# Decoder layer: the last four heads in units of two heads by eight batches, a new order of the tail, and a float32 output product

### Which function is being tuned?

```python
def _L0_attn_ref(x, W_Q, W_K, W_V, W_O):
    q = jnp.einsum('bsd,hed->bhse', x, W_Q)
    k = jnp.einsum('bsd,hed->bhse', x, W_K)
    v = jnp.einsum('bsd,hed->bhse', x, W_V)
    scores = jnp.einsum('bhse,bhme->bhsm', q, k) * scale
    scores = jnp.where(causal, jnp.float32(-1000000000.0), scores)
    pattern = jax.nn.softmax(scores, axis=-1)
    z = jnp.einsum('bhsm,bhme->bhse', pattern, v)
    return jnp.einsum('bhse,hde->bsd', z, W_O)
...
def _L0_xattn_ref(q, latent_kv, Wq, Wkv_expand, Wout):
    qp = q @ Wq.T
    k, v = jnp.split(latent_kv @ Wkv_expand.T, 2, axis=-1)
...
    attn = jax.nn.softmax(scores, axis=-1)
    out = jnp.einsum('bhqk,bhkd->bhqd', attn, vh)
    return out.transpose(0, 2, 1, 3).reshape(b, sq, H) @ Wout.T
...
def _L0_ffn_ref(x, U, V, W1, b1, W2, b2):
    h = jax.nn.relu(jnp.einsum('bsd,de->bse', x, W1) + b1)
    alpha = jax.nn.softmax(jnp.einsum('bse,ek->bsk', h, W2) + b2, axis=-1)
    vx = jnp.einsum('krd,bsd->bskr', V, x)
    uvx = jnp.einsum('kdr,bskr->bskd', U, vx)
    return jnp.einsum('bsk,bskd->bsd', alpha, uvx)
...
x = _layernorm(x + _L0_attn_ref(...))
x = _layernorm(x + _L0_xattn_ref(x, ctx_512, ...))
x = _layernorm(x + _L0_ffn_ref(x, ...))
```

### What does the change do?

- The last group of four heads goes in four units of two heads by eight batches: first both pairs of heads over batches 0 to 7, then over 8 to 15. Its output projection goes by pairs of heads; its parts are now two, one, two and two tiles, so the first two parts (384 tokens) need only the first eight batches.
- The rest of the program has a new hand-written order on every engine: norm, queries and cross attention of the first tokens stand between the units of the last group, and the experts' layer is shuffled too. For this, banks and buffers are assigned anew, the cross attention's query weights have buffers of their own and come early, and the loops over the groups end one group sooner, with the last one written out.
- The output product of cross attention is a plain float32 one: one matmul instead of three a term, with z2 and its weights not split.
- The probabilities of cross attention are transposed for each batch by itself: sixteen transposes of 56 rows instead of eight of 120 rows a pair.
- Two more parts of the first norm are normalized on ScalarE instead of VectorE.

The diff, cut to its core:

```diff
+        qkT = sb("qkT", [P, 2, N])
+        qT, kT = qkT[:, 0, :], qkT[:, 1, :]
         v = sb("v", [P, PAIRS, G * E])
-        prob = sb("prob", [P, 8, SLOT])
-        probn = sb("probn", [P, 8, SLOT])
+        probs = sb("probs", [P, 2, 8, SLOT])
+        prob, probn = probs[:, 0, :, :], probs[:, 1, :, :]
...
-        z2 = [halves(t, 0) for t in (z_h, z_l)]
+        z2 = qkT
...
-        q2 = flat(v)[:, 0:GP * N].rearrange("p (g n) -> p g n", g=GP)
-        p2 = [raw[:, i, :].rearrange("p (h m) -> p h m", m=SLOT) for i in (Q_, K_, O_)]
-        pT2 = [flat(t)[:, at:at + HP * ROWS].rearrange("p (h n) -> p h n", h=HP)
-               for t, at in ((raw, V_ * W), (xraw, 0))]
+        x1_low = [t[:, V_, 0:KD * LOW].rearrange("p (k n) -> p k n", k=KD) for t in (w_h, w_l)]
+        q2 = flat(xraw).rearrange("p (g n) -> p g n", g=GP)
+        p2 = [raw[:, Q_, :].rearrange("p (h m) -> p h m", m=SLOT), probs[:].rearrange("p a b m -> p (a b) m"),
+              ctx_raw[:, 0:XH, :]]
+        pT2 = [flat(v)[:, at:at + 2 * HP * S].rearrange("p (r h m) -> p r h m", r=2, m=S) for at in (0, 2 * HP * S)]
         avT = [[flat(t)[:, i * 512:(i + 1) * 512].rearrange("p (c n) -> p c n", c=KR) for i in range(2)]
                for t in (xt_h, xt_l)]
-        wq2 = [t[:, Q_, :].rearrange("p (k n) -> p k n", k=KD) for t in (w_h, w_l)]
-        wout = [t[:, K_, :].rearrange("p (k n) -> p k n", k=KD)[:, :, 0:D] for t in (w_h, w_l)]
+        wout = raw[:, K_, :].rearrange("p (k n) -> p k n", k=KD)[:, :, 0:D]
...
+        def part_tiles(j):
+
+            return (range(0, 2), range(2, 3), range(3, 5), range(5, 7))[j]
...
-            with pool.Fori(1, NG) as g:
+            with pool.Fori(1, NG - 1) as g:
                 group(g)
+            last = (NG - 1) * G
             for m in (Q_, K_):
-                split_lo(m, qk_cols(m, G - 1), (NG + 1) * G)
+                pool.wait_ge(qk_ready, last * 4)
+                split_lo(m, qk_cols(m, G - 1), NG * G)
+            norm(last)
+            pool.wait_ge(wq_hi, 1)
+            pool.tensor_tensor(wq_l[:], wq_raw, wq_h[:].bitcast(F32), ALU.subtract).then_inc(wq_lo, 1)
+            pool.wait_ge(w_lo[Q_], NG * G)
+            pool.memset(p2[0][:, :, S:SLOT], 0.0).then_inc(p2_zeroed, 1)
+            for h in range(2):
+                split_lo(O_, half(O_, h), (NG - 1) * 2 + h + 1)
+            norm(last + 1)
+            norm(last + 2)
...
+            inverse_deviation(2)
+            norm2(0)
+            inverse_deviation(3)
+            norm2(1)
+            norm2(2)
+            split_lo(K_, w1_cols, NG * G + 1)
+            norm2(3)
+            norm2(4)
             split_lo(O_, half(O_, 0), NG * 2 + 1)
+            inverse_deviation(4)
+            split_lo(V_, half(V_, 0), NG * 2 + 1)
+            split_lo(V_, half(V_, 1), NG * 2 + 2)
...
-                act.wait_ge(t2_ready, p + 1)
-                if p >= 2:
-                    act.wait_ge(z2_ready, p - 1)
-                act.copy(pT2[p % 2][0:ROWS, :, :],
-                         b_st[0:ROWS, :, :].rearrange("p a (h n) -> p (a h) n", n=P)[:, :, 0:ROWS]
-                         ).then_inc(t2_evac, 1)
-
-            def evac_z2_hi(p):
+                act.wait_ge(t2_ready, 2 * p + 2)
+                act.wait_ge(*((z2_ready, p - 1) if p >= 2 else (z_ready, NH * 2)))
+                act.copy(pT2[p % 2][0:ROWS, :, :, :],
+                         b_st[0:ROWS, :, 0:HP * S].rearrange("p r (h m) -> p r h m", m=S)).then_inc(t2_evac, 1)
+
+            def evac_z2(p):
                 act.wait_ge(z2_ready, p + 1)
-                act.copy(z2[0][:, :, p * 2 * S:(p + 1) * 2 * S], z2_bank).then_inc(z2_hi, 1)
+                act.copy(z2[:, :, p * 2 * S:(p + 1) * 2 * S], z2_bank).then_inc(z2_evac, 1)
...
-            def evac_z2_lo(p):
-                dve.wait_ge(z2_hi, p + 1)
-                cols = slice(p * 2 * S, (p + 1) * 2 * S)
-                dve.tensor_tensor(z2[1][:, :, cols], z2_bank, z2[0][:, :, cols].bitcast(F32),
...
+            evac_xT(0, x1_low)
+            evac_xT(1, x1_low)
+            center(last + 3)
+            row_sums(last + 3)
+            evac_z_lo_unit(last + 2, 2)
+            max2(0)
+            sub2(0)
+            evac_z_lo_unit(last + 3, 3)
+            sums2(0)
+            recip2(0)
+            add_o_step(LAST, 2)
+            moments(0, 2, (o_added, LAST * 4 + 3))
+            max2(1)
+            sub2(1)
+            add_o_step(LAST, 3)
+            moments(0, 3, (o_added, LAST * 4 + 4))
+            evac_xT(2, x1)
+            max2(2)
+            sub2(2)
+            sums2(1)
+            evac_xT(3, x1)
+            recip2(1)
+            max2(3)
+            sub2(3)
+            sums2(2)
+            recip2(2)
+            max2(4)
+            sub2(4)
...
+            def qk_unit(s, u):
+                batches = slice(u // 2 * NB // 2, (u // 2 + 1) * NB // 2)
+                for n in range(2):
+                    h = 2 * (u % 2) + n
+                    for m in (Q_, K_):
+                        wh, wl = qk_weights(m, h)
+                        pe.wait_ge(w_lo[m], LAST * G + h + 1)
+                        pe.wait_ge(qk_evac, s * 4 + 2 * n + m - 1)
+                        three(b_qk[m][:, 0:HALF],
+                              [((wh[:, k, :], wl[:, k, :]), (xt_h[:, k, batches, 0:S], xt_l[:, k, batches, 0:S]))
+                               for k in range(KD)]).then_inc(qk_ready, 1)
...
+            def pv_unit(s, u):
+
+                pe.wait_ge(pt_ready, s + 1)
+                pe.wait_ge(v_evac, NG * VT)
+                pe.wait_ge(z_hi, s * 2)
+                pe.wait_ge(z_lo, s * 2)
+                if u == 2:
+                    pe.wait_ge(v_moved, NG * 2 * VT * 16)
+                for slot, c, r in ((slot, c, r) for slot in range(PAIRS) for c in range(2) for r in range(2)):
+                    e = (2 * (u % 2) + slot // 4) * E + c * SLOT
+                    rows = slice(SLOT * r, SLOT * r + S)
+                    mm = pe.matmul(b_z[SLOT * c:SLOT * (c + 1), r, slot * S:(slot + 1) * S],
+                                   v[rows, 4 * (u // 2) + slot % 4, e:e + SLOT], pT[rows, slot, 0:S],
+                                   start=True, stop=True)
+                    if slot == PAIRS - 1 and c == 1:
+                        mm.then_inc(z_ready, 1)
...
-                for h in range(HP):
-                    mm = pe.transpose(b_st[0:ROWS, h // 4, (h % 4) * P:(h % 4) * P + ROWS],
-                                      p2[p % 3][0:ROWS, 2 * h:2 * h + 2, :].rearrange("p a m -> p (a m)")[:, 0:ROWS],
-                                      ident[0:ROWS, 0:ROWS])
-                mm.then_inc(t2_ready, 1)
+                pe.wait_ge(*((t2_evac, p) if p > 0 else (values_placed, 2)))
+                for h, r in ((h, r) for h in range(HP) for r in range(2)):
+                    rows = slice(SLOT * r, SLOT * r + S)
+                    mm = pe.transpose(b_st[0:ROWS, r, h * S:(h + 1) * S],
+                                      p2[p % 3][rows, 2 * h:2 * h + 2, :].rearrange("p a m -> p (a m)")[:, 0:ROWS],
+                                      ident[rows, rows])
+                    if h == HP - 1:
...
-                    mm = three(b_qk[1][:, i * D:(i + 1) * D],
-                               [(tuple(z[:, k, cols] for z in z2), tuple(w[:, k, :] for w in wout))
-                                for k in range(KD)])
+                    for k in range(KD):
+                        mm = pe.matmul(b_z[:, 1, i * D:(i + 1) * D], z2[:, k, cols], wout[:, k, :],
+                                       start=(k == 0), stop=(k == KD - 1))
...
+            last = LAST * G
+            qk_unit(last, 0)
+            transposes(last - 1)
+            scores(last)
+            pv(last - 1, G - 1, LAST - 1)
+            values(LAST)
+            project(LAST - 1)
+
+            qk_unit(last + 1, 1)
+            transposes(last)
+            scores(last + 1)
+            pv_unit(last, 0)
+
+            qk_unit(last + 2, 2)
+            transposes(last + 1)
+            scores(last + 2)
+            pv_unit(last + 1, 1)
+            def project_part(j, n):
+
+                pe.wait_ge(z_lo, (last + 1 + n + (2 if j >= 2 else 0)) * 2)
+                if j >= 2:
+                    pe.wait_ge(xT_lo, j - 1)
+                project_heads(LAST, j, range(2 * n, 2 * n + 2), first=(n == 0), last=(n == 1))
+
+            pe.wait_ge(w_lo[O_], 2 * NG)
+            pe.wait_ge(o_added, LAST * 4)
+            project_part(0, 0)
+            project_part(1, 0)
+            project_part(0, 1)
+            project_part(1, 1)
+
+            qk_unit(last + 3, 3)
+            transpose_x(0)
+            transpose_x(1)
+            scores(last + 3)
+            transposes(last + 2)
+            queries(0)
+            queries(1)
+            pv_unit(last + 2, 2)
+            scores2(0)
+            transposes(last + 3)
+            latent_values(0)
+            pv_unit(last + 3, 3)
+            project_part(2, 0)
```

(253 more changed lines are left out.)

343 lines of the change are left out of this document (159 added, 184 removed).

### What does the profiler show before the change?

One profiled execution on the slowest core, in us unless ns is written; L12 is line 12 of the kernel. 1 busy time (PEld: TensorE's weight loads), 2 busy tenths in 40 slices (PEclk: granted clock), 3 DMA queues, 4 the chain that ended last, 5 costly groups with the idle time before them and its releaser, 6 DMA issues.

```text
span 299.0 us, 8127 instructions
## 1 busy us (share of the span) xinstructions
PE 278.3 (93%) x3342; PEld 245.1 (82%) x3342; DVE 157.4 (53%) x325; ACT 150.3 (50%) x308; POOL 96.0 (32%) x120
## 2 busy tenths in 40 slices
PE   8899899999999999999999999999886787999982
PEld 4778799889999989999988999989864466898972
DVE  3667577401155550225552115555869998567665
ACT  3583567540467642067764026754546656634341
POOL 6514235600146510016631012661234334310111
PEclk9999999999999999999999999999999999999998
DMA  7885000440000351000062000020000000000021
GB/s 218 224 261 161 11 3 3 142 163 11 0 2 2 85 208 22 2 2 2 2 213 87 13 2 2 2 72 2 1 0 2 2 3 2 0 2 2 0 70 53
DMA packets 9327, 15.39 MB, mean 51 GB/s; under 512 B 3600, under 2 KB 6160, under 8 KB 9296
## 3 DMA queue, kind: packets, MB, share of 16 engines
q1 hardware_dynamic: 9152, 14.79, 16.1%
q10 hardware_dynamic: 144, 0.13, 0.1%
HBM read 13.08 MB, written 0.92 MB: 47 GB/s over the span
## 4 chain that ended last, share of the span: by engine, by line
PE 70%; DVE 10%; issue 6%; POOL 4%; ACT 4%; DMA 3%; SPq 3%; POOLq 0%; DVEq 0%; ACTq 0%
PE b_vo L971 27%; PE b_qk L971 21%; PE b_z L1050 4%; PE b_st L1033 4%; PE b_st L971 2%; PE b_z L971 2%; SPq L289 2%; DMA xraw<-xT 2%; POOL w_l L353 2%; PE b_st L1017 2%; DVE mx L886 2%; DVE raw L893 2%; DVE rs L875 1%; PE b_st L1251 1%; POOL raw L412 1%
## 5 line engine op out<-in xcount | busy, mean ns | idle before, releaser
L353 POOL TENSOR_TENSOR w_l<-raw,w_h 128x256 fp32r<-128x256 f32 (+1 forms) x50 | 45.7, 928 | 70.9 <-ACT w_h L437 61.9
L971 PE MATMUL b_qk<-xt_h,w_h 128*128 128x448 f32 x128 | 47.8, 373 | 0.9 <-DVE xt_l L802 0.9
L971 PE MATMUL b_qk<-xt_l,w_h 128*128 128x448 f32 x128 | 46.6, 364 | 0.0
L971 PE MATMUL b_qk<-xt_h,w_l 128*128 128x448 f32 x128 | 46.6, 364 | 0.0
L451 ACT COPY qT<-b_qk 128x448 f32<-128x448 f32 x32 | 17.0, 532 | 40.8 <-PE b_qk L971 39.6
L701 DVE TENSOR_TENSOR prob<-b_st,mask 120x448 f32<-120x448 f32 x16 | 10.0, 624 | 48.6 <-PE b_st L1033 48.6
L725 DVE TENSOR_TENSOR acc<-b_vo,acc 128x512 f32<-128x512 f32 (+1 forms) x16 | 10.0, 624 | 43.6 <-PE b_vo L971 43.6
L346 POOL TENSOR_TENSOR probn<-prob,rinv 120x448 f32<-120x448 f32 x16 | 15.1, 941 | 55.0 <-DVE rinv L712 55.0
L971 PE MATMUL b_vo<-w_h,z_h 128*128 128x256 f32 x112 | 31.6, 283 | 0.5 <-POOL w_l L353 0.5
L971 PE MATMUL b_vo<-w_l,z_h 128*128 128x256 f32 x112 | 31.3, 280 | 0.0
L971 PE MATMUL b_vo<-w_h,z_l 128*128 128x256 f32 x112 | 31.3, 280 | 0.0
(11 more groups left out here) (164 smaller groups left out, 629.1 us busy)
## 6 DMA issues: line engine op xcount, KB each, us to landing
raw<-weights SPq DMA_DIRECT2D x18, 512.0 KB, 5.1
acc<-x SPq DMA_DIRECT2D x1, 896.0 KB, 6.0
v<-v SPq DMA_DIRECT2D x56, 16.0 KB
raw<-weights SPq DMA_DIRECT2D x2, 384.0 KB, 9.1
out<-acc SPq DMA_DIRECT2D x3, 256.0 KB, 2.1
ctx_raw<-ctxT SPq DMA_DIRECT2D x2, 238.0 KB, 8.8
xraw<-xT SPq DMA_DIRECT2D x2, 224.0 KB, 3.4
xraw<-xT SPq DMA_DIRECT2D x1, 448.0 KB, 6.0
```

Source lines behind the costliest of these rows:

```text
L353: pool.tensor_tensor(cols(w_l), cols(raw), cols(w_h).bitcast(F32), ALU.subtract).then_inc(w_lo[m], 1)
L971: last = pe.matmul(out_, a, b, start=(start and n == 0), stop=(stop and n == len(steps) - 1), **kw)
```

### How long did it take before?

| what | before |
|---|---|
| median of 3 runs | 300.59 us (300.32 to 300.65) |
| profiled execution, its own time | 301.14 us |
| its span in the profile | 299.0 us |
| TensorE (PE) busy | 278.3 us, 93% |
| VectorE (DVE) busy | 157.4 us, 53% |
| ScalarE (ACT) busy | 150.3 us, 50% |
| GpSimd (POOL) busy | 96.0 us, 32% |
| TensorE in the chain of waits that ended last | 70% of the span |

### What did the forecast say?

TensorE bounds the kernel until VectorE sets the pace in cross attention (205 to 255 us). Overlap recovers 8 of 11 us, the end chain about 1: 300.6 - 9 = 291.6 us; predicted 291.5 us, 80% between 286.5 and 297.5.

### Did it help?

Run time went down by 3.0%.

| | before | after |
|---|---|---|
| median | 300.62 us (300.32 to 304.04) | 291.38 us (290.74 to 292.34) |
| ratio | | 0.9695, 95% interval 0.9656 to 0.9734 |
| span of the profiled execution | 299.0 us | 289.4 us |
| TensorE busy | 278.3 us | 275.5 us |
| TensorE idle (span less busy) | 20.7 us | 13.9 us |

What follows compares the result with a forecast made beforehand.

Steps and rivals of the forecast that it cites:

- the sum: Whole kernel: 8 of 11 us recovered by overlap, about 1 us from the shorter end chain; 300.6 - 9 = 291.6 us.
- the 8 us for the overlap: Cross-attention stretch and the one behind it: TensorE's lost 9.4 and 1.6 us, of which 8 of 11 us are recovered.
- Where the kernel is bound: TensorE bounds 150 to 195 us; from 205 to 255 us VectorE is busy 43.0 of 50 us and TensorE loses 9.4.
- The chain at the end gets about 1 us shorter: End of the kernel, where TensorE drains: a shorter chain there saves about 1 us more.
- The plain product counts as nothing on TensorE: Cross attention's output product: between 3.3 us saved and 1.2 us lost on TensorE, against 4.9 us split; counted as nothing.
- The transposes count as nothing: Cross attention's probabilities: the shorter transposes were counted as no change in time.
- The way to the other side: Last units: fixed orders of five engines interlock, TensorE waits 12 us more than it saves, 303 us; slower had chance 0.10.

### Why was the prediction right?

It said 291.5 us, from 286.5 to 297.5; measured were 291.4 us. The direction and the main cause were right. That the number came out within 0.1 us is luck: of the terms of the sum, about 1 us at the end did not come, the plain product was worth 3 to 4 us where nothing was put down, and the 8 us for the overlap were reached only with that product's help.

The main cause: cross attention starts while TensorE still works on the last four heads, so VectorE's softmax of the first pairs of batches no longer stands in the open, that is, in time in which TensorE waits for it. The first cross-attention scores moved from 217.7 us to 206.3 us. With the new order and units alone, and all arithmetic as before, the kernel had a ratio of 0.9748 to before, 7.6 of the 9.2 us; its median was 5.4 us below that of the kernel before. The interval of this ratio is 0.9666 to 0.9829, so the share of the order lies between 5 us and all of it. With the first two pairs held back behind the last projection, the gain was gone (ratio 1.0004), though up to 4.1 us of that loss are matmuls at a lower clock. The rest of the gain is the arithmetic, and it depends on the order. The plain product and the short transposes alone, in the old order, had a ratio of 0.9946, with medians 0.4 us apart. In the new order, putting the split product back cost 3.3 us in the trace and 4.1 us by the ratios. What the new order of the experts' layer and the two norms on ScalarE bring by themselves was not measured.

- *Where the kernel is bound.* The prediction said that TensorE waits in the cross-attention stretch because VectorE is the slower there, and that 11 us of idle time up to 290 us are to be had, of which 8 come back. Right: the same stages lost 9.4 and 1.6 us before, and 2.7 and 0 us after, which is 8.3 us. A new wait of 1.2 us arose ahead of them, for the low half of z of a unit of two heads by eight batches, and 0.6 us there went: 7.7 us net. But the overlap alone did not bring this. With the new order and the arithmetic as before, TensorE was idle for 294.3 - 279.1 = 15.2 us of the span, against 20.7 us before and 13.9 us in the changed kernel, and 5.1 us of its waits were for low halves of z2, cross attention's result. The prediction had these halves go from VectorE, and did not put a price on it.
- *The chain at the end gets about 1 us shorter.* Wrong. From the last expert sum on VectorE to the end of the span it was 299.0 - 292.0 = 7.0 us before and 289.4 - 282.4 = 7.0 us after. The last tile's norm and store are as they were.
- *The plain product counts as nothing on TensorE.* On TensorE the size was inside the bounds given (between 3.3 us saved and 1.2 lost): it lost 1.1 us. But it was counted on TensorE alone. What mattered was the wait: with the split product put back in the new order, the time from the first scores to the end grew by 3.3 us, and TensorE waited about 6 us in all for VectorE's low halves. The term was mis-sized by 3 to 4 us. In the old order the plain product alone had a ratio of 0.9978, not told from no change. By the Trainium skill, "FP8 and Floating Point Precision", section "TensorE Precision Notes", a true float32 product takes four passes through the array. Against the three matmuls of the split one, this gives an estimate of a third more time for the plain product. The trace has 1.73 us against 1.41 us, 23% more, and the measurement decides.
- *The transposes count as nothing.* Wrong for TensorE's own time; for the kernel's time no run shows it wrong. Sixteen of 56 rows take 0.60 us where eight of 120 rows took 0.88 us, an estimated 2.2 us of TensorE's time over eight pairs. The Trainium skill, "TensorE: Matmul & The Clock Gate", section "Part 3: Packing small matmuls", says that matmuls on different row tiles of the array run concurrently. The trace fits this, but does not prove it: the two batches lie on different row halves, and a transpose is done every 38 ns, where 56 of the 120 columns' share of the long one's 110 ns would be 51 ns. In the time of the kernel the transposes do not show: in the old order 300.52 us with the short ones and 300.31 us with the long ones, and in the new order, with the split product put back, 295.70 us with the short ones and 295.47 us with the long ones.
- *What was not in the sum.* Ahead of 190 us the kernel after lost 0.9 us more than the one before; one wait in there, for the moves of values inside SBUF, grew by 1.5 us (1.4 us before, 2.9 us after). So the balance of the span is 7.7 us of idle time and 2.8 us of busy time gained, 0.9 us lost: 9.6 us. Of the 2.8 us, transposes less product explain 1.1; the rest is not traced to a line.
- *The way to the other side.* The prediction named an interlock of the fixed orders with 12 us of waits. It did not happen in the change, but a small move made one: with the first two pairs a few positions later and one sum ahead of a maximum, the kernel took 303.8 us, 12 us more than the changed one. TensorE waited 9.2 us for two subtractions there. With the pairs as late but the engines in step it took 300.0 us, so the interlock itself is about 4 us of the 12.

### What carries over to other kernels?

Where a slower engine sets the pace of one stage and idles in the stage before, cut the last piece of that earlier stage so that part of the data is finished early, and start the later stage on it; look for the first start of the later stage in the trace. Its shift is not yet the gain: it was 11.4 us here for a gain of 9.2 us, and 12.0 us for one of 5.4 to 7.6 us where the low halves were kept. Price a leaner operation by the link that it takes out of the chain, not by its own time, and in the order in which it will run: here a product that costs TensorE 1.1 us more was worth 3 to 4 us in the new order, and in the old one nothing that could be told from noise. In an order written out by hand, check each move on every engine: the same late start took 303.8 us with one sum ahead of a maximum, and 300.0 us with the engines in step.

### What did the runs show of the hardware?

- Waits turned into a low clock, but not always. In the kernel before TensorE was busy only 3.3 and 3.0 us in two neighbouring stretches of 5 us (230 to 240 us), and the granted clock stayed at 1.00, which is 2.4 GHz. With the two pairs held back and the engines in step it was busy 1.1 us of the 5 us from 220 to 225 us, and the granted clock then was 0.50, or 1.2 GHz, from 225 to 230 us and 0.60 on the mean of the next 5 us; twelve matmuls of 256 columns took 2.86 us instead of 1.70. After a single short wait the clock fell in one run and not in another. With the new order and the arithmetic as before, TensorE was busy all the time from 245 to 262 us, then waited 1.2 us for a low half of z2, and the clock was at 0.50 within 2 us and back at 1.00 by 267 us (two of these stretches are below). With only the split product put back, the same wait of 1.2 us stood before 266.9 us, and the clock stayed at 1.00. The Trainium skill, "TensorE: Matmul & The Clock Gate", section "What's actually happening", has these two levels, and says that activity releases the throttle. The trace agrees: the low stretches are at 0.50, and the clock came back while TensorE was busy.

```profile
262.00:263.00 1.00, 0.00 (x0) 0.00 (x0) 0.97 (x3) 0.00 (x0) 0.00 (x0) 1.00 0.00 0
...
264.00:265.00 1.00, 1.00 (x7) 1.00 (x6) 0.00 (x0) 0.00 (x0) 0.00 (x0) 0.50 0.00 0
```

- The moves of values inside SBUF in the first group landed at very different times in kernels whose moves are the same: 2.0 us on the chain before, 3.6 us after, 3.2 us with the new arithmetic in the old order. It is not the new order that makes them late: with it and the arithmetic as before they took 2.0 us. This alone shifts a span by 1.5 us, and it is why stretches of the trace were compared and not only spans. What makes them late was not tested.

```profile
PE b_z L1233 <- DMA v<-v: 2.9, 1, 2.9
```

That is TensorE's wait for them in the kernel after; the kernel before has:

```profile
PE b_z L1050 <- DMA v<-v: 1.4, 1, 1.4
```
